# The MLP's first layer as three passes over rounded and residual operands, with w1 split on GpSimd

## The chip, the cores and the metric

The kernel runs on the 8 cores of one Trainium2 chip, in one launch. All cores run the same program; each computes 128 of the 1024 rows (four batches of 256). The metric is the device time of the slowest core, in microseconds. Before the change it was 149.67 us, the median of two runs (149.25 and 150.09).

## The reference, cut to what matters

Three attention layers and an MLP, in fp32, on x of 4 x 256 rows of width 256:

```
x = x + tanh(gate) * attention0(x, layernorm(ctx))          # 16 heads of 16
for l in (1, 2):                                            # 16 heads of 128
    h = layernorm_l(x)
    q, k, v = h @ wq + bq, ctx @ wk + bk, ctx @ wv + bv     # k, v get one bias row more
    x = x + softmax(q k^T / sqrt(128)) v @ wo + bo
h = layernorm_mlp(x)
x = x + gelu(h @ w_fc1 + b_fc1) @ w_fc2 + b_fc2             # 256 -> 1024 -> 256
```

The change is in `h @ w_fc1` alone. In the kernel w_fc1 is `w1`: 256 x 1024, kept as 128 partitions x 2 row blocks x 1024 columns, 1 MB.

## The kernel before, in words

**Forms of a product.** TensorE multiplies a stationary block of weights (128 x 128) by a streamed one. The kernel has two forms. A plain fp32 product is one `matmul`, and the trace has it as two records, each with its own weight load. The other form splits both operands into a rounded part H (type fp32r) and a residual L = full - H, and sums three products of rounded operands, H*H, H*L and L*H (`three_passes`, lines 271 to 273). Before the change it stands for the keys' and values' projections, the scores, the output projections and the MLP's second layer. Plain fp32 stands where 128 columns are streamed: the queries' projections (line 436), probabilities times values (line 608), and the MLP's first layer (line 694).

**Order.** Each engine runs its own list, written out by hand, and semaphores tie the lists together. TensorE's list is: projections for four heads at a time (a "quad", 8 in all), put between the scores, transposes and value products of pairs of heads (16 pairs). SyncE issues nearly all transfers; their place in its queue is by a step number (`later`), which is the pair during which they are due, and each waits for the buffers that it overwrites. GpSimd makes the residuals of the weights: wvL and wkL (line 1119), woL (line 1127), w2L (line 1164). ScalarE and VectorE make the H parts. `wv_raw`, `wk_raw` hold the raw weights of two quads, `wkH`, `wkL`, `wvH`, `wvL` the split ones of two quads.

**The tail.** After the last output product (line 619, plain fp32) VectorE takes the statistics of the norm from PSUM (lines 881 to 887) and writes the normed rows in two halves (line 892). TensorE, which in the meantime multiplies zeros (`keep_warm`, line 450), transposes each half (line 404) into pt_ps and a_ps. ScalarE applies scale and offset to the first half (line 866, by line 713) and VectorE to the second (line 1088), giving hT, 128 x 2 x 128. Then comes the first layer (lines 682 to 697): 8 column blocks f of w1 by 2 row blocks kt, so 16 products of 128 streamed columns, two blocks f to a PSUM bank; blocks 0 and 2 go first for kt = 0, so that kt = 1 is wanted later. Whenever a bank is complete, ScalarE applies GELU to its two blocks (line 870), VectorE rounds the pair (line 1094) and takes the residual (line 1096), and TensorE's second layer (lines 698 to 704) adds 3 x 8 products of 256 columns into o_ps. Before the first of them it waits for xb = o_ps + bias rows (line 1090), which reads the same bank. VectorE adds xb (line 1099), and the result leaves by DMA.

**w1.** SyncE loads it at step 7, after the first attention layer has ended (`load_w1`, line 350), into its own tile w1_s (line 210).

Of the kernel before, what the change touches and what calls it, by code (L numbers as in the profile page):

```python
# [18 lines left out]
F32R = mybir.dt.float32r  # L19
# [3 lines left out]
P = 128  # L23
# [4 lines left out]
KT = HID // P  # L28
# [19 lines left out]
QUADS = LAYERS * HEADS // QUAD  # L48
LQ = HEADS // QUAD
PAIRS = LAYERS * HEADS // 2  # L50
# [3 lines left out]
FF = 1024  # L54
# [83 lines left out]
def build_program(nc, x_rows, x_t, ctx_rows, ctx_t, mask_rows, cols, ident_in, w0q, w0k, w0v, w0o,  # L138
                  wv, wk, wq, wo, bv_rows, out_rows, w1, w2, out):
    with ExitStack() as ctx:  # L140
        def sb(name, shape, dt=F32, on=ctx):
            return on.enter_context(nc.sbuf_tensor(name, shape, dt))

        def sem(name):
            return ctx.enter_context(nc.semaphore(name))
# [8 lines left out]
        def ring_bank(item):  # L154
            return ring[RING_AT[item] % RING_BANKS]
# [6 lines left out]
        xn = sb("xn", [P, HID])  # L162
        zero, eps = sb("zero", [P, P]), sb("eps", [P, 1])
        hT = sb("hT", [P, KT, P])
        rows_b = sb("rows_b", [P, LAYERS + 1, HID])
        ln_st, ln_mv = sb("ln_st", [P, TT, 6]), sb("ln_mv", [P, TT, 2])
        ln_sd, ln_rstd = sb("ln_sd", [P, TT]), sb("ln_rstd", [P, TT])
# [39 lines left out]
        mask8, maskb = sb("mask8", [P, SEQ], U8, gated), sb("maskb", [P, SEQ], F32, gated)  # L207
        a0 = sb("a0", [P, NG0, P], F32, gated)
        gated.close()
        w1_s = sb("w1_s", [P, KT, FF])  # L210
        w2_s, w2H, w2L = sb("w2_s", [P, FT, HID]), sb("w2H", [P, FT, HID], F32R), sb("w2L", [P, FT, HID], F32R)

        gel = wq_raw[:, 0].rearrange("p (f q) -> p f q", q=P)
        gelH, gelL = [t[:, 0].rearrange("p k (f q) -> p (k f) q", q=P) for t in (wvH, wvL)]
        res = sb("res", [P, HID])
# [20 lines left out]

        ln_stat, ln_agg, ln_dev, ln_rs, ln_xn, ln_tr, ln_aff = [
            sem(n) for n in ("ln_stat", "ln_agg", "ln_dev", "ln_rs", "ln_xn", "ln_tr", "ln_aff")]
        consts, last_aff = sem("consts"), sem("last_aff")

        q0_mm, q0m_hi, q0m_lo, k0_mm, k0_hi, k0_lo, v0_mm, v0_zero, v0_cp = [
            sem(n) for n in ("q0_mm", "q0m_hi", "q0m_lo", "k0_mm", "k0_hi", "k0_lo",
# [62 lines left out]
        def flat(ap):  # L305
            return ap.rearrange("p a b -> p (a b)")
# [4 lines left out]
        @block.sync  # L311
        def _(sp):
            def load_wv(n):
                if n >= 2:
                    sp.wait_ge(wv_hi[(n - 2) % WSLOTS], split_count(n - 2, 2))
                    sp.wait_ge(wv_lo[(n - 2) % WSLOTS], split_count(n - 2, 2))
                sp.dma_start(wv_raw[:, n % 2, :], wv[n]).then_inc(d_wv[n % 2], 16)

            def load_wk(n):
                if n >= 2:  # L320
                    sp.wait_ge(wk_hi[(n - 2) % WSLOTS], split_count(n - 2, 2))
                    sp.wait_ge(wk_lo[(n - 2) % WSLOTS], split_count(n - 2, 2))
                sp.dma_start(wk_raw[:, n % 2, :], wk[n]).then_inc(d_wk[n % 2], 16)

            def load_beta(n):
                if n >= 2:
                    sp.wait_ge(v_add, TT * (n - 2) + TT)
                if n == 1:
                    sp.wait_ge(d_rows_out, 16)
                src = beta_rows[n]  # L330
                spread = bass.AP(tensor=src.tensor, offset=src.offset, ap=[[QW, COPIES], [0, P // COPIES], [1, QW]])
                sp.dma_start(beta[:, n % 2, :], spread).then_inc(d_beta[n % 2], 16)

            def load_wq(n):
                if n >= 2:
                    sp.wait_ge(q_mm, 2 * (n - 2) + 2)
                sp.dma_start(wq_raw[:, n % 2, :], wq[n]).then_inc(d_wq[n % 2], 16)

            def load_wo(n, h):
                if n >= 2:  # L340
                    sp.wait_ge(wo_hi, 2 * (n - 2) + h + 1)
                    sp.wait_ge(wo_lo, 2 * (n - 2) + h + 1)
                sp.dma_start(half(wo_raw[:, n % 2], h), half(wo[n], h)).then_inc(d_wo[n % 2][h], 16)


            def load_rows():
                sp.dma_start(flat(rows_b[:, :, :]), bass.AP(tensor=out_rows.tensor, offset=out_rows.offset,
                                                            ap=[[0, P], [1, (LAYERS + 1) * HID]])).then_inc(d_rows, 16)

            def load_w1():  # L350
                sp.wait_ge(x_add, 1)
                sp.dma_start(flat(w1_s[:, :, :]), w1).then_inc(d_w1, 16)

            def load_w2():
                sp.wait_ge(x_add, 1)
                sp.dma_start(flat(w2_s[:, :, :]), w2).then_inc(d_w2, 16)

            sp.dma_start(flat(c_rows[:, :, :]), ctx_rows).then_inc(d_crows, 16)
            sp.dma_start(x[:, :], x_rows).then_inc(d_x, 16)
            sp.dma_start(flat(w0q_s[:, :, :]), w0q).then_inc(d_w0q, 16)  # L360
            sp.dma_start(prm[:, :], cols).then_inc(d_prm, 16)
            sp.dma_start(flat(w0k_s[:, :, :]), w0k).then_inc(d_w0k, 16)
            sp.dma_start(mask8[:, :], mask_rows).then_inc(d_mask, 16)
            sp.dma_start(flat(w0v_s[:, :, :]), w0v).then_inc(d_w0v, 16)
            load_wv(0)
            load_wk(0)
            load_wv(1)
            sp.dma_start(flat(w0o_s[:, :, :]), w0o).then_inc(d_w0o, 16)
            load_wk(1)
            load_beta(1)  # L370

            done_at = {item[:2]: step for step in sorted(POOL_LO) for item in POOL_LO[step]}
            later = [(max(2 * (n - 2) + h, n + h - 2), load_wo, n, h) for n in range(1, QUADS) for h in range(2)]
            for n in range(2, QUADS):
                later += [(done_at[V, n - 2], load_wv, n), (BETA_AT[n], load_beta, n),
                          (done_at[K, n - 2], load_wk, n), (2 * (n - 2) - 1, load_wq, n)]
            later += [(-8, load_wq, 0), (-6, load_wq, 1), (-5, load_wo, 0, 0), (-5, load_wo, 0, 1)]
            later += [(5, load_w2), (7, load_w1), (-4.5, load_rows)]
            for step, load, *quad in sorted(later, key=lambda entry: entry[0]):
                load(*quad)  # L380
            sp.wait_ge(f2_add, 1)
            sp.dma_start(out, res[:, :]).then_inc(d_out, 16)
            sp.wait_ge(d_out, 16)
# [3 lines left out]
        def _(pe):  # L387
# [291 lines left out]
            keep_warm(9)  # L679
            last_transposes()  # L680
            keep_warm(1)
            pe.wait_ge(d_w1, 16)

            first_two = [(0, 0), (2, 0), (0, 1), (2, 1)]
            for f, kt in first_two + [(f, kt) for f in (1, 3, 4, 5, 6, 7) for kt in range(KT)]:
                i, j = f // 2, f % 2
                if j == 0 and kt == 0:
                    take_bank(("F", i))
                if f == 0:
                    if kt == 0:  # L690
                        pe.wait_ge(ln_aff, KT * (NORMS - 1) + 1)
                    else:
                        pe.wait_ge(last_aff, 1)
                mm = pe.matmul(ring_bank(("F", i))[:, j * P:(j + 1) * P], w1_s[:, kt, f * P:(f + 1) * P], hT[:, kt, :],  # L694
                               start=kt == 0, stop=kt == KT - 1)
                if j == 1 and kt == KT - 1:
                    mm.then_inc(f1_mm, 1)
            pe.wait_ge(w2_lo, W2_PARTS)
            pe.wait_ge(xb_add, LAYERS + 1)
            for f in range(FT):  # L700
# [7 lines left out]
        def _(act):  # L708
# [154 lines left out]

            load_table(ACT.Sqrt, 2 * NORMS - 2)
            norm_deviation(NORMS - 1)
            norm_affine(NORMS - 1, 0, hT[:, 0, :], pt_ps[:, 0:P])
            load_table(ACT.Gelu, 2 * NORMS - 1)
            for f in range(FT):
                act.wait_ge(f1_mm, f // 2 + 1)
# [5 lines left out]
        def _(dve):  # L875
# [158 lines left out]
            for l in range(LAYERS):  # L1034
# [14 lines left out]
                for p in range(first, min(last + 2, PAIRS - 2)):  # L1049
# [16 lines left out]
                    if p == last + 1:  # L1066
# [18 lines left out]

            dve.wait_ge(ln_tr, NORMS + 1)
            c = C_LN + (NORMS - 1) * 2 * KT + 1
            dve.tensor_scalar(hT[:, 1, :], a_ps[:, 0:P], prm[:, c:c + 1], prm[:, c + KT:c + KT + 1],
                              ALU.mult, ALU.add).then_inc(last_aff, 1)
            dve.tensor_tensor(xb[:, :], o_ps[:, 0:HID], rows_b[:, LAYERS, :], ALU.add).then_inc(xb_add, 1)  # L1090
            for i in range(FT // 2):
                f = slice(2 * i, 2 * i + 2)
# [10 lines left out]
        def _(pool):  # L1103
# [49 lines left out]
            for l in range(LAYERS):  # L1153
                for p in range(l * LP, (l + 1) * LP):
                    if p < PAIRS - 1:
                        split_wo_lo(p // 2, p % 2)
                    if p % LP == 0:
                        pool.wait_ge(x_add, l + 1)
                        pool.tensor_tensor(xb[:, :], x[:, :], rows_b[:, l, :], ALU.add).then_inc(xb_add, 1)
                    splits_lo(p)  # L1160
                    if W2_AT <= p < W2_AT + W2_PARTS:
                        i = p - W2_AT
                        pool.wait_ge(w2_hi, i + 1)
                        pool.tensor_tensor(w2_part(w2L, i), w2_part(w2_s, i), as_f32(w2_part(w2H, i)),
                                           ALU.subtract).then_inc(w2_lo, 1)
                    if p % 2 == 1 and VSLOTS <= p // 2 + VSLOTS < QUADS:
                        key_bias(p // 2 + VSLOTS)


# ---- launch: the inputs laid out for the program, the cores' rows joined  # L1170
# [66 lines left out]
```

## Time and profile before

| | us |
|---|---|
| median of two runs | 149.67 |
| the profiled execution | 149.55 |
| its span, first to last instruction of the slowest core (core 6) | 147.8 |
| spans of all cores | 145.5 to 147.8 |
| TensorE busy | 140.5 (95%) |
| VectorE / ScalarE / GpSimd busy | 104.5 / 102.3 / 72.1 |

How to read it: times are in us from the first instruction on core 6. PE is a TensorE matmul and PEld a weight load (which overlaps PE), DVE is VectorE, ACT ScalarE, POOL GpSimd, SP SyncE; a q behind the name is the engine's queue. A matmul's duration contains the time through the array, 0.27 us or more; what it costs in a stream of matmuls is the distance of the starts. Tiles are shown by their memory: the MLP's GELU values lie in the wq_raw memory and their split parts in the wvH and wvL memory, and w1 and w2 are both shown as w_s.

### The profile page before, as it was taken

To read this page: it belongs to the slowest core of one execution; us is meant where nothing else is said; L and a number is where in the kernel's file an instruction comes from. 1 tells how busy PE (TensorE), PEld (TensorE's weight loads), DVE (VectorE), ACT (ScalarE), POOL (GpSimd) and SP (SyncE) were. 2 spreads that over 40 slices of the span, in tenths; PEclk is the share of its full clock that TensorE was granted. 3 is DMA by queue.
4 is the path that set the end of the run, shared out by engine and by line. 5 is a ranking of instruction groups with operands and counts; after the bars stand their busy time and mean duration, and the time that the engine had idled before them with its cause. 6 is when DMAs were issued, how large, how long until landed. Compare 5 with 4: busy or idle time off the path is not lost.

```text
span 147.8 us, 3291 instructions; the slowest of 8 cores (145.5 to 147.8 us)
## 1 busy us (share of the span) xinstructions
PE 140.5 (95%) x1084; PEld 126.7 (86%) x1084; DVE 104.5 (71%) x331; ACT 102.3 (69%) x278; POOL 72.1 (49%) x78
## 2 busy tenths in 40 slices
PE   7799599999999999999999999999999999999992
PEld 7655488778779999999999998998999999979892
DVE  2773857787565598968778956558989999843471
ACT  4662957997877589879767855855888667636650
POOL 5300883688360059848797950005869965300000
PEclk9999999999999999999999999999999999999999
DMA  4999465497799069985945972004867200000001
GB/s 120 195 271 350 164 163 202 101 342 183 239 328 239 29 242 230 230 279 176 326 116 186 301 254 92 0 4 155 343 157 207 71 0 0 4 0 0 4 0 35
DMA packets 8545, 23.43 MB, mean 159 GB/s; under 512 B 1032, under 2 KB 1416, under 8 KB 8272
## 3 DMA queue, kind: packets, MB, share of 16 engines
q1 hardware_dynamic: 8440, 23.05, 51.6%
q10 hardware_dynamic: 88, 0.16, 0.4%
q8 instruction: 9, 0.15, 0.4%
q14 instruction: 8, 0.07, 0.1%
HBM read 22.95 MB, written 0.26 MB: 157 GB/s over the span
## 4 chain that ended last, share of the span: by engine, by line
PE 65%; ACT 10%; DVE 7%; DMA 6%; issue 6%; SPq 2%; POOL 1%; ACTq 0%; DVEq 0%
PE ring L436 9%; PE a_ps L608 8%; PE ring L271 8%; PE ring L273 7%; PE ring L272 7%; DMA wv_raw<-wv 6%; PE pt_ps L513 5%; ACT pr L746 5%; DVE pr L906 3%; PE o_ps L271 3%; PE o_ps L273 3%; PE o_ps L272 3%; PE ring L694 3%; PE sc L273 2%; PE sc L271 2%
## 5 line engine op out<-in xcount | busy, mean ns | idle before, releaser
L1127 POOL TENSOR_TENSOR woL<-wo_raw,woH 128x512 fp32r<-128x512 f32 x15 | 19.3, 1283 | 26.3 <-DVE woH L949 26.3
L1119 POOL TENSOR_TENSOR wvL<-wv_raw,wvH 128x512 fp32r<-128x512 f32 x15 | 19.7, 1324 | 13.6 <-ACT wvH L737 13.6
L1119 POOL TENSOR_TENSOR wkL<-wk_raw,wkH 128x512 fp32r<-128x512 f32 x16 | 20.9, 1324 | 6.8 <-ACT wkH L737 6.7
L906 DVE TENSOR_SCALAR_CACHE_REDUCE pr<-pr,rs 128x256 f32<-128x256 f32 x48 | 21.1, 478 | 0.8
L271 PE MATMUL ring<-ctxH,wkH 128*128 128x256 f32 x64 | 19.0, 298 | 0.0
L272 PE MATMUL ring<-ctxL,wkH 128*128 128x256 f32 x64 | 17.8, 279 | 0.0
L273 PE MATMUL ring<-ctxH,wkL 128*128 128x256 f32 x64 | 17.8, 279 | 0.0
L746 ACT ACTIVATE pr<-sc,nb 128x257 f32<-128x257 f32 x32 | 14.9, 477 | 4.1 <-DVE nb L899 3.9
L754 ACT ACTIVATE pt<-pt_ps 128x512 f32<-128x512 f32 x24 | 14.3, 594 | 4.7 <-PE pt_ps L513 4.5
L436 PE MATMUL ring<-hT,wq_raw 128*128 128x128 f32 x128 | 16.9, 275 | 0.0
L925 DVE SCALAR_TENSOR_TENSOR kL<-ring,kH 128x512 fp32r<-128x512 f32 x16 | 11.0, 690 | 7.5 <-ACT kH L761 7.5
L608 PE MATMUL a_ps<-pt,v 128*128 128x128 f32 x120 | 16.0, 276 | 0.0
L436 PEld LDWEIGHTS ring<-hT,wq_raw 128*128 128x128 f32 x128 | 15.7, 191 | 0.2
L513 PE MATMUL pt_ps<-ident,pr 128*128 128x128 f32 x96 | 15.0, 278 | 0.5 <-DVE pr L906 0.2
L271 PE MATMUL ring<-wvH,ctxH 128*128 128x512 f32 x32 | 13.8, 431 | 1.7 <-POOL wvL L1119 1.7
L781 ACT ACTIVATE aH<-a_ps,prm 128x128 fp32r<-128x128 f32 x30 | 9.4, 365 | 8.5 <-PE a_ps L608 8.4
L608 PEld LDWEIGHTS a_ps<-pt,v 128*128 128x128 f32 x120 | 14.7, 191 | 0.3 <-issue 0.2
L513 PEld LDWEIGHTS pt_ps<-ident,pr 128*128 128x128 f32 x96 | 10.7, 141 | 3.1 <-DVE pr L906 2.3
L942 DVE SCALAR_TENSOR_TENSOR aL<-a_ps,prm,aH 128x128 fp32r<-128x128 f32 x30 | 9.1, 345 | 6.0 <-ACT aH L781 5.9
L272 PE MATMUL ring<-wvL,ctxH 128*128 128x512 f32 x32 | 12.6, 395 | 0.0
L273 PE MATMUL ring<-wvH,ctxL 128*128 128x512 f32 x32 | 12.6, 395 | 0.0
L918 DVE TENSOR_TENSOR v<-ring,beta 128x512 f32<-128x512 f32 x16 | 10.9, 686 | 2.0 <-PE ring L273 2.0
(139 smaller groups left out, 373.9 us busy)
## 6 DMA issues: line engine op xcount, KB each, us to landing
wv_raw<-wv SPq DMA_DIRECT2D x8, 512.0 KB, 6.5
wk_raw<-wk SPq DMA_DIRECT2D x8, 512.0 KB, 5.9
wq_raw<-wq SPq DMA_DIRECT2D x8, 512.0 KB, 6.5
wo_raw<-wo SPq DMA_DIRECT2D x16, 256.0 KB, 5.2
w_s<-w SPq DMA_DIRECT2D x2, 1024.0 KB, 8.4
beta<-beta_rows SPq DMA_DIRECT2D x7, 256.0 KB
w0o_s<-w0o SPq DMA_DIRECT2D x1, 512.0 KB, 12.3
rows_b<-out_rows SPq DMA_DIRECT2D x1, 384.0 KB, 8.1
```

Source lines behind the costliest of these rows:

```text
L271: pe.matmul(dst, lhs[0], rhs[0], start=first, stop=False)
L272: pe.matmul(dst, lhs[0], rhs[1], start=False, stop=False)
L273: return pe.matmul(dst, lhs[1], rhs[0], start=False, stop=last)
L436: mm = pe.matmul(dst[:, h * P:(h + 1) * P], wq_raw[:, n % 2, c:c + HD], hT[:, kt, :], start=kt == 0, stop=kt == KT - 1)
L513: mm = pe.transpose(pt_ps[:, c:c + P], pr[:, s % 2, h, tt * P:(tt + 1) * P], ident[:, :])
L608: mm = pe.matmul(heads_bank(p, h), v[:, n % VSLOTS, tt, hh * HD:(hh + 1) * HD], pt[:, (G0 + p) % PT_SLOTS, (h * TT + tt) * P:(h * TT + tt ...
L746: e = act.activation(pr[:, s % 2, h, 0:width], src[:, h, 0:width], ACT.Exp, bias=nb[:, s % 2, h:h + 1], scale=scale, accum_out=sm[:, s % 2 ...
L754: act.activation(pt[:, s % PT_SLOTS, :], pt_ps[:, :], ACT.Copy).then_inc(pt_cp, 1)
L906: t = dve.tensor_scalar(pr[:, s % 2, h, 0:SEQ], pr[:, s % 2, h, 0:SEQ], rs[:, s % 2, h:h + 1], None, ALU.mult, ALU.add, accum_out=told[:, ...
L925: dve.scalar_tensor_tensor(kL[:, n % VSLOTS, hh:hh + 2, 0:SEQ], ring_bank((K, p))[:, :].rearrange("p (h t) -> p h t", h=2), SCALE, as_f32( ...
L1119: pool.tensor_tensor(half(flat(lo[:, n % WSLOTS]), h), half(raw[:, n % 2, :], h), as_f32(half(flat(hi[:, n % WSLOTS]), h)), ALU.subtract). ...
L1127: pool.tensor_tensor(half(flat(woL[:, n % 2]), h), half(wo_raw[:, n % 2], h), as_f32(half(flat(woH[:, n % 2]), h)), ALU.subtract).then_inc ...
```

## The change

The three-pass form is put in place of plain fp32 for the first layer.

- TensorE: 48 products of rounded operands instead of 16 fp32 ones. For blocks f = 0 and 2 the two products with hTH come first (kt = 0, then 1), then the product with hTL for each kt; the other blocks run all three products of both kt in turn. The wait for the transfer becomes a wait for the four residual parts of w1.
- Rows: ScalarE writes hTH[0] instead of hT[0]; VectorE writes hTH[1], then both full halves again, and subtracts twice.
- w1: its own tile is gone. It is loaded into the wv_raw memory, once the values' weights of the last two quads are split, and GpSimd copies (rounds) and subtracts it in four parts of 128 x 512 into the memory of wkH and wkL, at the end of its list.

```diff
@@ tiles
+        hTH, hTL = sb("hTH", [P, KT, P], F32R), sb("hTL", [P, KT, P], F32R)
-        w1_s = sb("w1_s", [P, KT, FF])
+        w1_raw = wv_raw[:, :, :].rearrange("p a b -> p (a b)")
+        w1H, w1L = [t[:, :, :, :].rearrange("p w k q -> p (w k q)") for t in (wkH, wkL)]
@@ SyncE
             def load_w1():
-                sp.wait_ge(x_add, 1)
-                sp.dma_start(flat(w1_s[:, :, :]), w1).then_inc(d_w1, 16)
+                for n in (QUADS - 2, QUADS - 1):
+                    sp.wait_ge(wv_hi[n % WSLOTS], split_count(n, 2))
+                    sp.wait_ge(wv_lo[n % WSLOTS], split_count(n, 2))
+                sp.dma_start(w1_raw, w1).then_inc(d_w1, 16)
-            later += [(5, load_w2), (7, load_w1), (-4.5, load_rows)]
+            later += [(5, load_w2), (done_at[V, QUADS - 1], load_w1), (-4.5, load_rows)]
@@ TensorE
-            pe.wait_ge(d_w1, 16)
-
-            first_two = [(0, 0), (2, 0), (0, 1), (2, 1)]
-            for f, kt in first_two + [(f, kt) for f in (1, 3, 4, 5, 6, 7) for kt in range(KT)]:
+            pe.wait_ge(w1_lo, KT * FF // 512)
+
+            def first_layer(f, kt, passes, first, last):
                 i, j = f // 2, f % 2
-                if j == 0 and kt == 0:
+                if j == 0 and first:
                     take_bank(("F", i))
-                if f == 0:
-                    if kt == 0:
-                        pe.wait_ge(ln_aff, KT * (NORMS - 1) + 1)
-                    else:
-                        pe.wait_ge(last_aff, 1)
-                mm = pe.matmul(ring_bank(("F", i))[:, j * P:(j + 1) * P], w1_s[:, kt, f * P:(f + 1) * P], hT[:, kt, :],
-                               start=kt == 0, stop=kt == KT - 1)
-                if j == 1 and kt == KT - 1:
+                for n, (w, h) in enumerate(passes):
+                    c = kt * FF + f * P
+                    mm = pe.matmul(ring_bank(("F", i))[:, j * P:(j + 1) * P], w[:, c:c + P], h[:, kt, :],
+                                   start=first and n == 0, stop=last and n == len(passes) - 1)
+                if j == 1 and last:
                     mm.then_inc(f1_mm, 1)
+
+            rounded, rest = [(w1H, hTH), (w1L, hTH)], [(w1H, hTL)]
+            for kt in range(KT):
+                if kt == 0:
+                    pe.wait_ge(ln_aff, KT * (NORMS - 1) + 1)
+                else:
+                    pe.wait_ge(last_aff, 1)
+                for f in (0, 2):
+                    first_layer(f, kt, rounded, kt == 0, False)
+            for kt in range(KT):
+                pe.wait_ge(last_lo, kt + 1)
+                for f in (0, 2):
+                    first_layer(f, kt, rest, False, kt == KT - 1)
+            for f in (1, 3, 4, 5, 6, 7):
+                for kt in range(KT):
+                    first_layer(f, kt, rounded + rest, kt == 0, kt == KT - 1)
@@ ScalarE
-            norm_affine(NORMS - 1, 0, hT[:, 0, :], pt_ps[:, 0:P])
+            norm_affine(NORMS - 1, 0, hTH[:, 0, :], pt_ps[:, 0:P])
@@ VectorE
+            dve.tensor_scalar(hTH[:, 1, :], a_ps[:, 0:P], prm[:, c:c + 1], prm[:, c + KT:c + KT + 1],
+                              ALU.mult, ALU.add).then_inc(last_aff, 1)
+            dve.wait_ge(ln_aff, KT * (NORMS - 1) + 1)
+            dve.tensor_scalar(hT[:, 0, :], pt_ps[:, 0:P], prm[:, c - 1:c], prm[:, c + KT - 1:c + KT],
+                              ALU.mult, ALU.add).then_inc(last_full, 1)
             dve.tensor_scalar(hT[:, 1, :], a_ps[:, 0:P], prm[:, c:c + 1], prm[:, c + KT:c + KT + 1],
-                              ALU.mult, ALU.add).then_inc(last_aff, 1)
+                              ALU.mult, ALU.add).then_inc(last_full, 1)
+            for kt in range(KT):
+                dve.wait_ge(last_full, kt + 1)
+                if kt == 1:
+                    dve.wait_ge(last_aff, 1)
+                dve.tensor_tensor(hTL[:, kt, :], hT[:, kt, :], as_f32(hTH[:, kt, :]), ALU.subtract).then_inc(last_lo, 1)
             dve.tensor_tensor(xb[:, :], o_ps[:, 0:HID], rows_b[:, LAYERS, :], ALU.add).then_inc(xb_add, 1)
@@ GpSimd, at the end of its list
+            pool.wait_ge(d_w1, 16)
+            pool.wait_ge(k_mm, PAIRS)
+            for i in range(KT * FF // 512):
+                pool.tensor_copy(half(w1H, i), half(w1_raw, i)).then_inc(w1_hi, 1)
+                pool.wait_ge(w1_hi, i + 1)
+                pool.tensor_tensor(half(w1L, i), half(w1_raw, i), as_f32(half(w1H, i)), ALU.subtract).then_inc(w1_lo, 1)
```

## Rows read from the trace of the kernel before

**Rows 1.** The page: busy time, then the span in 40 slices.

```profile
PE 140.5 (95%) x1084; PEld 126.7 (86%) x1084; DVE 104.5 (71%) x331; ACT 102.3 (69%) x278; POOL 72.1 (49%) x78
PEclk9999999999999999999999999999999999999999
DMA  4999465497799069985945972004867200000001
```

**Rows 2.** The chain that ended last, tail: start us, us, what.

```profile
137.78 0.47 ACT hT L713
138.25 0.14 issue
138.38 3.81 PE ring L694 x32
...
145.18 0.42 DVE res L1099
```

**Rows 3.** Timeline, all engines, tail: start us, us, engine, line, operation, tiles.

```profile
134.50 1.13 PE L619 MATMUL o_ps<-wo_raw,a_last 128*128 128x256 f32 x4
136.87 0.73 DVE L892 TENSOR_SCALAR xn<-o_ps,ln_mv,ln_rstd 128x128 f32<-128x128 f32 x2
138.03 0.41 DVE L1088 TENSOR_SCALAR hT<-a_ps,prm 128x128 f32<-128x128 f32 x1 [0.42 <-PE a_ps L404]
138.35 0.41 DVE L1090 TENSOR_TENSOR xb<-o_ps,rows_b 128x256 f32<-128x256 f32 x1
140.00 1.14 ACT L870 ACTIVATE wq_raw<-ring,prm 128x128 f32<-128x128 f32 x4 [0.24 <-PE ring L694]
140.65 0.29 DVE L1094 CAST wvH<-wq_raw 128x256 fp32r<-128x256 f32 x1 [1.88 <-ACT wq_raw L870]
140.98 0.42 DVE L1096 TENSOR_TENSOR wvL<-wq_raw,wvH 128x256 fp32r<-128x256 f32 x1
141.95 0.37 PE L271 MATMUL o_ps<-w2H,wvH 128*128 128x256 f32 x1
142.23 0.63 ACT L870 ACTIVATE wq_raw<-ring,prm 128x128 f32<-128x128 f32 x2 [0.27 <-PE ring L694]
143.22 0.43 DVE L1096 TENSOR_TENSOR wvL<-wq_raw,wvH 128x256 fp32r<-128x256 f32 x1
```

**Rows 4.** Timeline, TensorE: products of rounded operands, 256 and 512 columns.

```profile
119.16 0.28 PE L272 MATMUL ring<-ctxL,wkH 128*128 128x256 f32 x1
120.30 0.28 PE L273 MATMUL ring<-ctxH,wkL 128*128 128x256 f32 x1
128.22 0.39 PE L271 MATMUL ring<-wvH,ctxH 128*128 128x512 f32 x1
128.46 0.39 PE L272 MATMUL ring<-wvL,ctxH 128*128 128x512 f32 x1
```

**Rows 5.** Weight loads by line: ns min/median/max, first and last start.

```profile
L694 PEld LDWEIGHTS ring<-hT,w_s x32: 186/192/192, 138.4 to 141.8; 128*128 128x128 f32 x32
L272 PEld LDWEIGHTS ring<-ctxL,wkH x64: 187/188/192, 20.8 to 120.1; 128*128 128x128 f32 x64
L543 PEld LDWEIGHTS a_ps<-pt,v0p x64: 106/109/110, 22.9 to 40.7; 128*32 128x32 f32 x64
L513 PEld LDWEIGHTS pt_ps<-ident,pr x96: 137/141/145, 17.6 to 130.7; 128*128 128x128 f32 x96
```

**Rows 6.** Timeline, GpSimd from 113 us, and its memset by line.

```profile
113.25 1.30 POOL L1127 TENSOR_TENSOR woL<-wo_raw,woH 128x512 fp32r<-128x512 f32 x1
114.50 1.47 POOL L1119 TENSOR_TENSOR wvL<-wv_raw,wvH 128x512 fp32r<-128x512 f32 x1
125.97 1.28 POOL L1127 TENSOR_TENSOR woL<-wo_raw,woH 128x512 fp32r<-128x512 f32 x1 [0.94 <-DVE woH L949]
L1133 POOL MEMSET v0p<- 128x1024 f32 x1 | 1.0, 951 | 0.0
```

**Rows 7.** Timeline of SyncE's queue, and the landing of both w transfers.

```profile
99.50 0.43 SPq L352 DMA_DIRECT2D w_s<-w  x1
109.62 5.33 SPq L343 DMA_DIRECT2D wo_raw<-wo  x2
DMA to landing us min/median/max: 7.6/8.4/9.1
```

**Rows 8.** VectorE beside GpSimd: a cast in the timeline, then two lines' durations.

```profile
113.32 1.50 DVE L1065 CAST w2H<-w_s 128x512 fp32r<-128x512 f32 x1
L906 DVE TENSOR_SCALAR_CACHE_REDUCE pr<-pr,rs x48: 475/478/481, 16.1 to 129.9; 128x256 f32<-128x256 f32 x48
L1018 DVE TENSOR_TENSOR wvL<-wv_raw,wvH 128x512 fp32r<-128x512 f32 x1 | 0.7, 691 | 1.5 <-ACT wvH L737 1.5
```

More of the change, by code:

```diff
@@ L238, in build_program @@
             sem(n) for n in ("ln_stat", "ln_agg", "ln_dev", "ln_rs", "ln_xn", "ln_tr", "ln_aff")]
-        consts, last_aff = sem("consts"), sem("last_aff")
+        consts, last_aff, last_full, last_lo = [sem(n) for n in ("consts", "last_aff", "last_full", "last_lo")]
+        w1_hi, w1_lo = sem("w1_hi"), sem("w1_lo")
         q0_mm, q0m_hi, q0m_lo, k0_mm, k0_hi, k0_lo, v0_mm, v0_zero, v0_cp = [
```

## The prediction

> **What bounds the kernel now.** I read the page's header and busy shares first: TensorE 95% busy, with the clock granted in full in all slices [rows 1]. So what counts is TensorE's order of work. The chain of waits of the last 15 us then says what each step of the tail waits for [rows 2]: one wait on ScalarE's hT (0.47 us), 32 records of line 694 (3.81 us), the second layer's records 0.12 us apart, and `res` on VectorE. From 138.38 us on TensorE never stops: the last record of line 694 ends at 142.19 (138.38 + 3.81, so it starts near 141.9), and the second layer starts at 141.95 [rows 3]. ScalarE and VectorE run behind it with room: the last pair of GELUs ends at 142.86, its residual at 143.65 (143.22 + 0.43), and the record that needs it is number 19 of the second layer, at about 144.2. GpSimd has nothing after 127.25 [rows 6]. The first layer is thus on the path with its whole length, from 138.38 to 141.95, 3.57 us (141.95 - 138.38).
>
> **Sum: the products.** Before: 16 fp32 products, each two records [rows 2], 32 x 0.1116 = 3.57 us. After: 48 products of rounded operands, which make one record each where the trace has such products (line 271 with 128x256: 64 records for 64 products). The price of one with 128 columns stands in no row; all rounded products here have 256 columns or more. Bounds: 256 columns at full clock come every 0.114 us (119.16 to 120.30, ten steps), 0.12 in the second layer [rows 4]. If the streamed columns set the pace, 128 would be half, 0.057 us; the array does take 0.235 for 512 columns [rows 4], twice the 0.114 of 256. If a product of rounded operands this narrow ran as a full fp32 one, it would be two records, 0.223 us. In between lies the load of the weights, and the rows speak for that: a load of 128x128 takes 191 ns for fp32 and 188 for rounded operands, a load of 128x32 takes 109 [rows 5]. That is 82 ns for 96 columns, 0.85 ns a column, so 128 columns need about 0.109 us, whatever is streamed past them. Every product has another weight block (w1H and w1L in turn), so each pays it. I take 0.114 us, the nearest rounded row: 48 x 0.114 = 5.47 us, **+1.90 us**.
>
> **A rule against that.** The rows show the same load time for fp32 and rounded weights, 0.19 us, while the transposes load in 0.14 [rows 5]. The Trainium skill ("TensorE: Matmul & The Clock Gate", section on back-to-back issue gap) gives about 81 ns for each pair of load and 128-column matmul, and its section on Fast Weight Load has it on for 128 weights of a type that is not FP32. By 81 ns, called an estimate, the products would take 48 x 0.081 = 3.9 us instead of 5.47. The equal load times speak against a fast load of rounded weights.
>
> **The rows' residuals (VectorE).** Before, VectorE makes hT's second half from 138.03 to 138.44 and then xb [rows 3]. After: hTH[1] (same place), hT[0], hT[1], two subtractions, then xb. Successive 128x128 operations that read PSUM start 0.33 us apart (two xn in 0.73) [rows 3], so hT[0] starts at 138.36 (ScalarE's hTH[0] ends at 138.24, in time), hT[1] at 138.69. A subtraction of 128x256 takes 0.425 [rows 3]; 128x512 takes 0.69 [rows 8], so a column costs 1.04 ns and 128x128 takes 0.29. So hTL[0] is ready at about 139.4 and hTL[1] at 139.65, and TensorE has them 0.12 later (as hT at 138.24 lets it start at 138.38 [rows 2]). By then it has issued its 8 rounded products: 138.38 + 8 x 0.114 = 139.29. It stalls to about 139.5, **+0.2**, and the second residual comes as the first two products end. Bounds: 0, if TensorE is slower than that; 0.5, if each operation waits for the whole 0.41 of the one before. xb ends near 140.1 and is wanted only by the second layer: nothing. ScalarE's affine only changes its destination: nothing.
>
> **GELUs.** The first pair is now ready after 18 products: 138.38 + 17 x 0.114 + 0.2 + 0.28 (a record's length) + 0.11 = 140.9 against 140.00. Then it is TensorE's pace again. The first layer ends at 138.38 + 5.47 + 0.2 = 144.05. The last pair is read from 144.3, its residual is ready at 144.3 + (143.65 - 142.23) = 145.7 [rows 3]; record 19 of the second layer comes at 144.05 + 18 x 0.12 = 146.2. Hidden with 0.5 us to spare.
>
> **The weights' halves (GpSimd).** Four copies and four subtractions after its last woL (ends 127.25), each with a wait on its own semaphore. Subtraction: 1.28 us, up to 1.47 beside other work [rows 6]. A copy of 128x512 is in no row: below, a memset of 128x1024 takes 0.95, so 512 columns not under 0.5; above, it reads one operand fewer than the subtraction, 1.28. I take 0.8, nearer the memset, since that too has no second operand. 4 x (0.8 + 1.28 + 0.15) = 8.9, end at **136.2**. Bounds 4 x (0.5 + 1.28 + 0.1) = 7.5 to 4 x (1.28 + 1.47 + 0.15) = 11.6: 134.8 to 138.9. TensorE asks at about 138.25. So nothing, at most +0.6; the cover is the tail of attention and the last norm. The Trainium skill ("GPSIMD Engine Reference", section on elementwise work) has one pass over 512 elements at 769 ns; with it the end would be an estimated 136.1.
>
> **The transfer.** w1 was issued at 99.5 and landed 7.6 us later [rows 7]. Now SyncE waits until the values' weights of the last two quads are split, the last at 114.50 + 1.47 = 115.97 [rows 6]. Ahead of it in the queue stands the last wo load, issued by 114.95 [rows 7]: no new wait there. Behind it stands only the output. Issue near 116.1, landing by 125 at the slowest of the two w loads (9.1), 2 us before GpSimd is free; the DMA engines are idle there. The wait on the last key projection (over by 120.6 [rows 4]) is past as well. The 1 MB taken out of 99 to 108 relieves transfers for which no wait of the chain is seen there: nothing. Lines 206 to 214 only rename storage.
>
> **Beside VectorE.** A cast that started at 113.32 took 1.50 instead of 0.42 while GpSimd's subtraction ran until 114.55 [rows 6, 8]. After 127.3 VectorE has no cast until 140.65, and its normalisations keep 0.475 to 0.481 us across the run with GpSimd busy or not [rows 8]: nothing.
>
> Sum: +1.90 + 0.2 = **+2.1 us**. The profiled execution took 149.55 (span 147.8), 0.12 below the median of the two runs: 149.55 + 2.1 = 151.65, 149.67 + 2.1 = 151.8, and I say **151.7**.
>
> **Rivals.**
> A, weight loads pace the products (0.109 to 0.13): +1.9 to +2.9, as above. **0.62.**
> B, columns pace them (0.057), or the skill's 81 ns. Even then nothing is won: TensorE has issued 8 products by 138.9 and waits for hTL until 139.5; with 0.057 the first pair of GELUs comes at about 140.35 instead of 140.00, eight GELUs at 0.285 and VectorE's 0.67 a pair [rows 3] let the second layer begin no sooner than 141.85. So 0 us; at 81 ns, 139.5 + 40 x 0.081 = 142.7, +0.8. Time 149.6 to 150.5. For: the pace of 512 columns against 256 [rows 4]. Against: the equal load times. **0.14.**
> C, a narrow rounded product runs in two records or four passes (0.223): 48 x 0.223 = 10.7, +7.1 and 0.2: 156.9. For: no rounded product under 256 columns exists here, 128-column ones all are plain fp32, and an fp32 record of 256 columns costs 0.24 us ((1.13 - 0.405) / 3 [rows 3]), twice a rounded one. It would show as 96 records or as one of 0.22. **0.12.** A milder form, the load of weights hidden only in part behind 53 ns of streaming (0.14 to 0.19): +3.3 to +5.7, about 154. **0.05.**
> D, GpSimd or the transfer is late, so that the wait on w1_lo decides, from an end after 138.25: +2.1 plus 0.6 to 2, about 153. Its place is the wait ahead of the first product; it decides if a copy costs over 1.3 us, or 1.1 beside subtractions of 1.47. **0.05.**
> E, faster. The point would be the transfer moved out of 99 to 108; it must win over 5 us to outweigh the rest, or the products must cost less than B and the residuals nothing, where the GELU chain leaves 0.1. About 146. **0.02.** The change does what it says; its product order is plain in the code.
>
> **Numbers.** A measurement of this kernel can tell about 2%, 3.0 us: 146.7 to 152.7. Slower by more: C with its milder form, 0.17, half of D and a sliver of A above 0.133 a product, 0.03 together: 0.20. Faster 0.02. Within: 0.78. The range takes A and B, most of D: 149.6 to 153.4; left out are C and the far ends, 0.2.
>
> **What would show it.** Line 694's successor: 48 records, first starts 0.11 apart (A), 0.06 (B), or 96 or 0.22 (C). First start at 138.4, otherwise D; a gap of about 0.2 after the eighth; first GELU near 140.9; second layer from 144.0; GpSimd's last subtraction before 137. A gap at the second layer's records would say that the GELU chain is short of cover. The prediction is wrong if the narrow product's price is not that of its weights.

## The result and the profile after

The changed kernel took 151.24 us (median of 23 runs) against 149.29 us for the kernel before (22 runs, taken anew). The ratio is 1.0116 with a 95% interval of 1.0083 to 1.0148, so 1.7 us slower, between 1.2 and 2.2. The interval excludes 1, and the size is under the 2% that the prediction takes a measurement of this kernel to tell. Ratios here and below leave out runs in which the chip was disturbed.

The page of the changed kernel (busy time, then TensorE's clock in 40 slices):

```profile
span 148.6 us, 3339 instructions; the slowest of 8 cores (147.2 to 148.6 us)
PE 143.4 (96%) x1100; PEld 129.4 (87%) x1100; DVE 106.2 (71%) x335; ACT 102.7 (69%) x278; POOL 79.5 (53%) x86
PEclk9999999999999999999999999999999999999999
```

TensorE has 16 records more than in [rows 1], GpSimd 8 and VectorE 4, and the clock is still granted in full. The same by line (count, ns min/median/max, first and last start):

```profile
L441 PE MATMUL ring<-hT,wq_raw x128: 270/275/347, 46.2 to 120.1; 128*128 128x128 f32 x128
L695 PE MATMUL ring<-hTH,wkH x16: 274/275/301, 137.3 to 142.5; 128*128 128x128 f32 x16
...
L695 PE MATMUL ring<-hTL,wkH x16: 274/275/327, 138.3 to 142.7; 128*128 128x128 f32 x16
L695 PEld LDWEIGHTS ring<-hTL,wkH x16: 186/192/192, 138.3 to 142.7; 128*128 128x128 f32 x16
```

Each of the three passes has 16 records for its 16 products (the one left out, w1L with hTH, too), of 0.27 us, and a load takes 192 ns as for fp32 [rows 5]. The timeline around the products (start us, us, engine, line, operation):

```profile
137.02 0.41 DVE L1105 TENSOR_SCALAR hTH<-a_ps,prm 128x128 fp32r<-128x128 f32 x1 [0.42 <-PE a_ps L409]
137.33 0.30 PE L695 MATMUL ring<-hTH,wkH 128*128 128x128 f32 x1
137.35 0.40 DVE L1108 TENSOR_SCALAR hT<-pt_ps,prm 128x128 f32<-128x128 f32 x1
137.67 0.40 DVE L1110 TENSOR_SCALAR hT<-a_ps,prm 128x128 f32<-128x128 f32 x1
137.99 0.48 DVE L1116 TENSOR_TENSOR hTL<-hT,hTH 128x128 fp32r<-128x128 f32 x2
138.14 0.27 PE L695 MATMUL ring<-hTH,wkL 128*128 128x128 f32 x1
138.32 0.67 PE L695 MATMUL ring<-hTL,wkH 128*128 128x128 f32 x4
138.82 0.28 PE L695 MATMUL ring<-hTH,wkH 128*128 128x128 f32 x1
139.69 1.30 ACT L887 ACTIVATE wq_raw<-ring,prm 128x128 f32<-128x128 f32 x4 [0.94 <-PE ring L695]
142.73 0.28 PE L695 MATMUL ring<-hTL,wkH 128*128 128x128 f32 x1
142.84 0.34 PE L274 MATMUL o_ps<-w2H,wvH 128*128 128x256 f32 x1
144.03 0.43 DVE L1123 TENSOR_TENSOR wvL<-wq_raw,wvH 128x256 fp32r<-128x256 f32 x1
146.04 0.42 DVE L1126 TENSOR_TENSOR res<-o_ps,xb 128x256 f32<-128x256 f32 x1 [1.58 <-PE o_ps L276]
```

The first layer lasts from 137.33 to 142.84, 5.51 us, where it lasted 3.57 [rows 2, 3]: **+1.94 us**. The last 36 products come every 0.1117 us ((142.73 - 138.82) / 35). Between the eighth product and the first that needs a residual there are 0.18 us, so TensorE stands still for 0.07. From the first product to `res` it is 8.71 us against 6.80 (145.18 - 138.38 [rows 2]), +1.91. That is all of the measured +1.7 within its interval.

The profiled executions differ by less, 150.4 against 149.55. This one reached its first product 1.05 us earlier, 137.33 against 138.38. The lead was there at the start: the first query projection began at 46.2 here and at 47.4 before, and from it to the first product both need 91.0 to 91.1 us. The other cores need 91.0 to 91.2, and their first query projections lie between 45.0 and 46.8 in both executions. So the lead belongs to the start-up of the two executions, not to the change.

GpSimd's end (timeline; the four pairs are alike):

```profile
124.94 1.28 POOL L1154 TENSOR_TENSOR woL<-wo_raw,woH 128x512 fp32r<-128x512 f32 x1 [1.01 <-DVE woH L966]
126.17 0.61 POOL L1198 CAST wkH<-wv_raw 128x512 fp32r<-128x512 f32 x1
126.86 1.30 POOL L1200 TENSOR_TENSOR wkL<-wv_raw,wkH 128x512 fp32r<-128x512 f32 x1
132.61 1.28 POOL L1200 TENSOR_TENSOR wkL<-wv_raw,wkH 128x512 fp32r<-128x512 f32 x1
```

It starts without a wait for the transfer (issued at 114.97, landed 5.9 us later) and is done at 133.89, 3.4 us before the first product.

### The profile page after: what moved, and what is told of

It reads as the page before. It is cut to its first block, busy times and chain, and to the rows that moved or that the text cites. A ratio compares the mean times of both kernels' runs of the same rounds, so it can differ in the third digit from the quotient of the medians.

```text
span 148.6 us, 3339 instructions; the slowest of 8 cores (147.2 to 148.6 us)
## 1 busy us (share of the span) xinstructions
PE 143.4 (96%) x1100; PEld 129.4 (87%) x1100; DVE 106.2 (71%) x335; ACT 102.7 (69%) x278; POOL 79.5 (53%) x86
## 4 chain that ended last, share of the span: by engine, by line
PE 70%; ACT 9%; DVE 7%; issue 6%; DMA 4%; SPq 2%; ACTq 0%; DVEq 0%
PE ring L441 8%; PE a_ps L613 8%; PE ring L274 8%; PE ring L276 7%; PE ring L275 7%; PE pt_ps L518 6%; ACT pr L763 5%; DMA w0v_s<-w0v 4%; PE ring L695 4%; DVE pr L923 3%; PE o_ps L274 3%; PE o_ps L276 3%; PE o_ps L275 3%; PE sc L276 2%; PE sc L274 2%
```

## The experiments

**What sets the price of a narrow rounded product.** The theory was the load of its weights; the rivals were the streamed columns, and a fixed price for an instruction. Two kernels halve one operand each. The diff shows the two operands alone; the part of the PSUM bank that is written shrinks with them, and half of the layer's result is left out.

```diff
-  w[:, c:c + P], h[:, kt, :]          # after: 128 weight columns, 128 streamed
+  w[:, c:c + P], h[:, kt, 0:64]       # stream64
+  w[:, c:c + 64], h[:, kt, :]         # weights64
```

> The changed kernel, with only 64 of the 128 rows streamed in each of the 48 products of the first layer (the other 64 rows' result is left out); the weight blocks stay 128x128. If the load of the weights paces the products (my theory), their starts stay 0.111 us apart and the layer takes 5.4 to 5.6 us from its first start to the second layer's. If the streamed columns set it (two cycles a column for a narrow rounded product), the distance falls to about 0.056 us. If it is a fixed price for each instruction, 0.111 as well: the next kernel tells that apart.

> The changed kernel, with weight blocks of 64 columns instead of 128 in the 48 products (half of the layer's results are left out); 128 rows are streamed as before. Load of the weights as the pace: a load of 64 columns costs about 64 x 0.85 = 0.055 us, so the starts move to 0.055 to 0.07 apart (the streamed columns then set 0.053 at least). Streamed columns at two cycles each, or a fixed price for each instruction: 0.111 as before. The loads' own duration should fall from 191 to about 137 ns.

Timeline, TensorE, of the kernel that streams 64:

```profile
140.03 0.28 PE L695 MATMUL ring<-hTH,wkH 128*128 128x64 f32 x1
140.14 0.28 PE L695 MATMUL ring<-hTH,wkL 128*128 128x64 f32 x1
140.25 0.28 PE L695 MATMUL ring<-hTL,wkH 128*128 128x64 f32 x1
```

and of the kernel that loads 64, with a row by line for its loads:

```profile
138.86 0.54 PE L695 MATMUL ring<-hTL,wkH 128*64 128x128 f32 x4 [0.33 <-DVE hTL L1116]
139.24 0.22 PE L695 MATMUL ring<-hTH,wkH 128*64 128x128 f32 x1
139.30 0.22 PE L695 MATMUL ring<-hTH,wkL 128*64 128x128 f32 x1
139.36 0.22 PE L695 MATMUL ring<-hTL,wkH 128*64 128x128 f32 x1
141.40 0.33 PE L274 MATMUL o_ps<-w2H,wvH 128*128 128x256 f32 x1
...
L695 PEld LDWEIGHTS ring<-hTH,wkL x16: 134/135/138, 137.9 to 141.2; 128*64 128x64 f32 x16
```

Half the streamed columns change nothing (0.11 us apart at full clock, 31 products from 140.03 to 143.38), half the weight columns nearly halve the distance (0.06) and take the load from 192 to 135 ns. A price by the streamed columns would have moved the first kernel and not the second, a fixed price neither. So it is the load, and neither rival. In the second kernel the clock was full and the layer still took 3.53 us (137.87 to 141.40), within 0.04 of the 3.57 of fp32: 8 products were out by 138.37 and TensorE then waited for the residuals until 138.86. Its one run took 148.96 us beside 148.53 of the kernel before.

The kernel that streams 64 came out at 154.72 us beside 148.53, which its products' price does not explain. The clock does (table by stage of its slowest core; behind the length of a stage stand the busy times of PE, PEld, DVE, ACT and POOL with their counts, then PEclk, the DMA share and GB/s):

```profile
138.50:143.20 4.70, 4.63 (x41) 4.61 (x41) 2.90 (x10) 3.02 (x8) 0.00 (x0) 1.00 0.02 3
143.30:144.60 1.30, 1.30 (x9) 1.30 (x9) 0.72 (x2) 0.23 (x1) 0.00 (x0) 0.54 0.00 0
144.70:147.00 2.30, 2.30 (x12) 2.30 (x12) 0.72 (x2) 0.62 (x2) 0.00 (x0) 0.50 0.00 0
```

Some 4.8 us after the first product (143.38 - 138.57) the granted clock fell from 1.00 to 0.50, 1.2 GHz. On the other cores it fell in the same layer, 2.9 to 5.0 us after the first product, and never before it. The expected layer length of at most 5.6 us was missed for that reason: 6.1 (138.57 to 144.64). All 8 cores show a mean clock of 0.967 to 0.978. The distance of 0.11 is read at full clock. It is one run; why streaming 64 columns brings the clock down is not shown.

**Is the fp32 form bound by the same load?** The same two cuts in the kernel before:

> The kernel before, with only 64 of the 128 rows streamed in each of its 16 fp32 products (32 records; the other rows' result is left out). If the load of the weights paces the narrow fp32 records too, the starts stay 0.111 us apart and the layer at 3.57 us. If they are bound by two cycles for each fp32 column alone, 0.056 and 1.8 us.

> The kernel before, with weight blocks of 64 columns in its 16 fp32 products (half of the layer's results are left out), 128 rows streamed. A 256-column fp32 record costs 0.24 us, so columns cost two cycles each and 128 of them 0.107: I expect the starts to stay at 0.111, since here load and columns cost the same. If only the load counts, 0.06.

The 32 records with 64 streamed columns and with 64 weight columns (timeline of each kernel):

```profile
137.40 3.76 PE L694 MATMUL ring<-hT,w_s 128*128 128x64 f32 x32 [0.17 <-ACT hT L713]
140.97 0.36 PE L271 MATMUL o_ps<-w2H,wvH 128*128 128x256 f32 x1
```

```profile
141.71 3.68 PE L694 MATMUL ring<-hT,w_s 128*64 128x128 f32 x32 [0.17 <-ACT hT L713]
145.32 0.39 PE L271 MATMUL o_ps<-w2H,wvH 128*128 128x256 f32 x1
```

3.57 and 3.61 us: neither cut helps, as expected of both. The reading that fits is that at 128 by 128 an fp32 record is held by its load and by its columns at the same price: a rounded product with a load as long is held at 0.1117, and an fp32 record of 256 columns costs 0.24, some twice as much as one of 128. No kernel halves both at once, and a fixed price of 0.11 for issuing an fp32 record would fit both cuts too. Against it stand fp32 records of the first attention layer in the kernel before, with 32 weight columns (timeline), of which 16 start within 0.4 us:

```profile
22.96 0.64 PE L543 MATMUL a_ps<-pt,v0p 128*32 128x128 f32 x16
```

Two records of 128 by 128, 0.223 us, thus stand against three loads, 0.335 us. The first kernel took 148.53 us, as much as the kernel before beside it; the second, at 152.95, had one core with its clock down between 11 and 23 us, at the start of the program, and only its tail is read here.

**Do the products alone carry the cost?** The fp32 form put back in the changed kernel; the wait for the rows' residuals goes with the products, all else is kept:

```diff
-            rounded, rest = [(w1H, hTH), (w1L, hTH)], [(w1H, hTL)]
+            rounded, rest = [(w1_raw, as_f32(hTH))], []
-            for kt in range(KT):
-                pe.wait_ge(last_lo, kt + 1)
-                ...                                  # and the two blocks' products with hTL
```

> The changed kernel with one part undone: the 16 fp32 products (32 records) take the place of the 48, over raw w1 and the rounded rows (so the rows' residuals are left out of the result); the transfer, GpSimd's splits and the wait for them, and VectorE's added work all stay, and the products no longer wait for the residuals. If the products and that wait are the whole cost: first start and layer length as in the kernel before (3.57 us), time equal to it within 0.3 us, ratio 1.00. If GpSimd's or VectorE's work or the moved transfer costs something elsewhere, ratio 1.005 to 1.012.

Measured 1.0031, interval 0.9988 to 1.0074. Its first layer is back at 3.56 us (timeline):

```profile
139.25 3.81 PE L695 MATMUL ring<-hTH,wv_raw 128*128 128x128 f32 x32
142.81 0.36 PE L274 MATMUL o_ps<-w2H,wvH 128*128 128x256 f32 x1
```

Its first product comes later than the 138.38 of the kernel before, which the expectation did not have. But this core had lost 1.1 us before its last query projection at 122.1, so before GpSimd turns to w1, and six of the other seven cores need 90.9 to 91.2 us from the first query projection to the first product, as in both other kernels (the seventh 91.5). So GpSimd's splits, the moved transfer and VectorE's added operations cost nothing that this measurement can tell; up to 0.7% stays open.

**The moved transfer alone**, in the kernel before:

```diff
-                sp.wait_ge(x_add, 1)
+                for n in (QUADS - 2, QUADS - 1):
+                    sp.wait_ge(wv_hi[n % WSLOTS], split_count(n, 2))
+                    sp.wait_ge(wv_lo[n % WSLOTS], split_count(n, 2))
...
-            later += [(5, load_w2), (7, load_w1), (-4.5, load_rows)]
+            later += [(5, load_w2), (done_at[V, QUADS - 1], load_w1), (-4.5, load_rows)]
```

> The kernel before with one part of the change alone: w1 is loaded only after the values' weights of the last quads are split, as in the changed kernel, but into its own tile. If the transfer's place is indifferent (my theory), ratio 1.000 within 0.3%. If moving it out of the busy stretch at 99 to 108 us relieved the wo and wq loads, it would be faster, ratio under 0.997, and the time from the second layer's first query projection to the MLP's first product would be shorter.

Measured 1.000, interval 0.997 to 1.003. The way from the first query projection to the first product stays at 91.1 to 91.2 us on all cores. So the place of the transfer is indifferent, within 0.3%.

**How deep GpSimd's cover is.** Three of the four parts are split twice:

```diff
+            for i in range(3):
+                pool.tensor_copy(half(w1H, i), half(w1_raw, i)).then_inc(w1_hi, 1)
+                pool.wait_ge(w1_hi, i + 1)
+                pool.tensor_tensor(half(w1L, i), ...).then_inc(w1_extra, 1)
+                pool.wait_ge(w1_extra, i + 1)
...                                              # in the loop over all four parts
-                pool.wait_ge(w1_hi, i + 1)
+                pool.wait_ge(w1_hi, i + 4)
```

> The changed kernel with three of the four copy-and-subtract pairs on GpSimd done twice, 3 x 1.93 = 5.8 us more. In the changed kernel they end at 133.9 and the first product starts at 137.3. So 3.4 us of cover is used up and the rest shows: first product about 5.8 - 3.4 = 2.4 us later, ratio 1.028 against the kernel before. If the cover were not real (a contention with VectorE, or another wait that hides it), the whole 5.8 us or nothing would show.

Measured 1.0683, interval 1.0637 to 1.0728: 10.2 us over the kernel before where a ratio of 1.028 would be 4.2, and 8.5 over the changed kernel (10.2 - 1.7), not 2.4. The wait alone was 3.1 us, where 2.4 was expected. What was missed is what the standing still does (timeline, then the stages of its slowest core):

```profile
138.49 0.95 POOL L1203 CAST wkH<-wv_raw 128x512 fp32r<-128x512 f32 x1
138.49 0.48 DVE L1116 TENSOR_TENSOR hTL<-hT,hTH 128x128 fp32r<-128x128 f32 x2
140.84 0.47 PE L695 MATMUL ring<-hTH,wkH 128*128 128x128 f32 x1 [3.13 <-POOL wkL L1205]
141.11 0.41 PE L695 MATMUL ring<-hTH,wkL 128*128 128x128 f32 x1
...
134.90:137.70 2.80, 2.80 (x24) 2.44 (x22) 1.68 (x6) 1.26 (x4) 2.64 (x4) 1.00 0.00 0
137.70:140.80 3.10, 0.01 (x1) 0.00 (x0) 1.61 (x6) 1.52 (x3) 3.01 (x3) 0.81 0.00 0
140.80:151.10 10.30, 10.26 (x48) 10.26 (x49) 2.16 (x6) 1.87 (x6) 0.00 (x0) 0.50 0.01 2
151.10:153.10 2.00, 2.00 (x11) 2.00 (x11) 0.72 (x2) 0.62 (x2) 0.00 (x0) 0.50 0.00 0
153.30:155.00 1.70, 1.70 (x16) 1.66 (x14) 0.00 (x0) 0.00 (x0) 0.00 (x0) 1.00 0.00 0
```

TensorE has nothing to do for 3.1 us, the clock is at 0.50 when it resumes, and stays there for the whole first layer and half of the second. The products are 0.213 us apart instead of 0.1117, and the layer takes 10.3 us instead of 5.5. So the price of a late feeder here is its lateness and then 4.8 us more in this layer, and about 1 in the second (some 10 products at 0.213 instead of 0.12), together 8.9 by this core's trace. The cover is real, and it has a cliff behind it.

**Fewer passes, and the stall.** Two passes have as many loads as the fp32 form:

```diff
-            rounded, rest = [(w1H, hTH), (w1L, hTH)], [(w1H, hTL)]
+            rounded, rest = [(w1H, hTH)], [(w1H, hTL)]
```

> The changed kernel without the products of w1L with hTH (that term is left out of the result): 32 products, as many records as fp32 has. Load pace: 32 x 0.1117 = 3.57 us plus a longer stall, since only four products are there to be done before the first residual: 137.33 + 4 x 0.1117 = 137.78 against 138.32, so 0.5 us; the layer takes 4.1 us and the kernel is 0.5 us over the kernel before, ratio 1.003. If the distance of the starts were set by anything that three passes share (0.17 for a group), the layer would keep over 5 us.

The trace of this kernel is as expected: the layer takes 4.17 us (138.18 to 142.35 on core 7), with a stall of 0.36 us before the first product with hTL (TensorE's rows of that timeline):

```profile
138.18 0.63 PE L695 MATMUL ring<-hTH,wkH 128*128 128x128 f32 x4
139.17 0.66 PE L695 MATMUL ring<-hTL,wkH 128*128 128x128 f32 x4 [0.36 <-DVE hTL L1116]
142.35 0.33 PE L274 MATMUL o_ps<-w2H,wvH 128*128 128x256 f32 x1
```

But the ratio was 1.0143 (1.0072 to 1.0213), too much. In three of its four runs some cores had a mean clock of 0.977 and spans of 149.6 to 151.0 us; none of the 23 runs of the kernel before beside it shows that value (three have a core at 0.965 or 0.966). So the stall was filled with two products of zeros (`keep_warm(2)` ahead of the wait for the residuals), and then the unfilled kernel was run once more:

> The kernel with two passes (no products of w1L with hTH, that term is left out), and two products of zeros (4 records) after the first four, where TensorE stood still until the residuals. In the runs with two passes some cores had a granted clock of 0.977 and a span 3 us longer, and the ratio was 1.014 instead of the 1.003 that its trace gives. If the standing still brings the clock down on these cores, filling it gives 1.003 and no core at 0.977; if the lower clock has nothing to do with it, 0.977 shows again and the ratio stays above 1.01.

> The kernel with two passes once more, with nothing in the gap (the products of w1L with hTH are left out). If standing still for half a microsecond before the residuals puts the clock at risk, some cores show 0.977 again, with the fall in the tail of their trace, and the ratio is again above the 1.005 of the filled variant; if the first 1.014 was chance, the ratio is 1.003 to 1.006 and no core is at 0.977.

Filled: 1.0050 (1.0009 to 1.0092), and no core at 0.977 in 10 runs. Unfilled again: 1.0078 (1.0035 to 1.0121), with a core at 0.977 in 2 of 10 runs. Together it is 5 of 14 against 0 of 10 (and 0 of 24 for the changed kernel, whose stall is 0.07 us). That fits standing still as what puts the clock at risk, and no more than fits. The first four runs were on another chip than the rest; on the same chip it is 2 of 10 against 0 of 10. A run of the kernel before, of 14 beside the repetition, has a core at 0.975, with no such stall. Neither of the two traces of the unfilled kernel has a core at 0.977. On none of their 16 cores did the clock fall at the stall or behind it, up to the last product, and the one core with a lower mean (0.986) lost it between 7 and 11 us. The intervals overlap too.

**The stall of the changed kernel.** A third column block is put ahead of the residuals, `for f in (0, 2, 4)`:

> The changed kernel with three column blocks instead of two (0, 2 and 4) in the part that runs before the residuals of the rows: 12 products are there to be done, 12 x 0.1117 = 1.34 us, past the 0.99 us after which the residual was there. The gap of 0.07 us after the eighth product goes; the first GELU can start 6 products later or so less the gap. The last product comes 0.05 to 0.1 us earlier, ratio 1.011. If the stall had been a real part of the cost (0.2 us or more), 1.009 or less; the trace tells that.

The layer takes 5.38 us (137.65 to 143.03) instead of 5.51, and after the twelfth product, at 138.90, the next starts at 139.01: no gap. The ratio, 1.0125 with 1.0031 to 1.022, can't show 0.13 us. The stall was a small part.

```profile
139.01 0.83 PE L695 MATMUL ring<-hTL,wkH 128*128 128x128 f32 x6
```

**Two halves on one load.** hTH and hTL lie side by side in one tile, and each weight block is loaded once for both. The halves of the result are not added, and w1L is multiplied with hTL too:

```diff
-  ...[:, j * P:(j + 1) * P], w[:, c:c + P], h[:, kt, :]
+  ...[:, j * 2 * P:(j + 1) * 2 * P], w[:, c:c + P], hTHL[:, kt, :, :].rearrange("p a b -> p (a b)")
```

> The changed kernel with hTH and hTL side by side as 256 streamed columns: 32 products (w1H and w1L, each times both) in place of 48, each with one weight load; the two halves of the result are not added, so the term with hTL is left out. All products wait for the residuals, with four products of zeros before. Price by the load of the weights (or by 256 columns): starts 0.114 us apart, the layer 3.65 us instead of 5.5; it starts about 1.0 us later. Together 0.8 to 0.9 us less than the changed kernel and 1.1 more than the kernel before, ratio 1.007. If a second half of columns cost as much as a product of its own, the layer would take 7 us and the ratio would be 1.03.

TensorE's rows on core 2 (timeline):

```profile
136.48 0.33 PE L410 MATMUL a_ps<-ident,xn 128*128 128x128 f32 x1
138.35 0.36 PE L696 MATMUL ring<-hTHL,wkH 128*128 128x256 f32 x1 [0.43 <-DVE hTHL L1114]
138.55 0.28 PE L696 MATMUL ring<-hTHL,wkL 128*128 128x256 f32 x1
...
142.27 0.28 PE L275 MATMUL o_ps<-w2H,wvH 128*128 128x256 f32 x1
```

The mechanism holds: twice the streamed columns on two thirds of the loads take 3.92 us instead of 5.51. The sizes were off. The distance is 0.120 us, not 0.114, and the start is 1.87 us after the second transpose's, 1.2 us later than in the changed kernel (137.33 - 136.66 = 0.67). So the gain over the changed kernel is 0.4 us by the trace, and the kernel before stays ahead by 1.5. The measured ratio, 1.0189 (1.0078 to 1.03), rests on two runs and doesn't tell it from the changed kernel.

No version was found that beats the kernel before.

## Why the prediction was right, and where its sizes were off

- **The bound.** TensorE's order of work in the tail was the path, before and after. The layer grew by 1.94 us and the way to `res` by 1.91.
- **The products.** One record each, paced by a weight load of some 0.11 us whatever is streamed: confirmed by the two halvings. The term was mis-sized slightly. The chosen 0.114 was that of the nearest rounded row, and the measured 0.1117 is that of the fp32 records, about halfway between it and the 0.109 that the loads' rows had given. 48 x 0.1117 - 3.57 = +1.79, where +1.90 was foretold.
- **The residuals.** VectorE's order came as written: operations 0.32 us apart, hTL complete 1.14 us after the first product (138.47 - 137.33), where 1.27 was foretold. The stall was to be 0.2; the layer's length above 48 x 0.1117 is 0.15, of which 0.07 is the gap after the eighth product.
- **GELUs.** The first at 2.36 us after the first product (foretold 2.5). The last residual is ready at 144.46, and the record that needs it comes at about 145.05 (143.01 + 17 x 0.12): 0.6 us of cover (0.5).
- **GpSimd.** A copy was taken at 0.8 and costs 0.61; the work took 7.7 us from 126.2, not 8.9. Hidden either way. The 769 ns for 512 elements of the Trainium skill ("GPSIMD Engine Reference", section on elementwise work) are above what this copy took.
- **The transfer.** Issued at 114.97 (foretold 116.1) and landed by 120.9 (foretold 125). It cost nothing, as the kernel with it alone shows (1.000); with that, rival E's point, a gain from moving it, falls too.
- **Rival B** (streamed columns, or about 81 ns for a pair) fell with the kernel that streams 64. The Trainium skill's figure for the pair ("TensorE: Matmul & The Clock Gate", back-to-back issue gap) was not reached by rounded fp32 operands here: 0.1117 us. Its side argument, that cheaper products would win nothing, held: at 0.06 a product the layer took 3.53 us.
- **Rival C** (two records, or 0.22 for each) fell with the 48 records, and its milder form (0.14 to 0.19) with their distance of 0.1117; 0.213 appears only at half clock.
- **Rival D's** price was wrong. The prediction gave a late GpSimd plus 0.6 to 2 us and never asked for the clock. With 3.1 us of lateness the kernel lost 8.5 us on the changed one. It did not decide here, because the cover was 3.4 us.
- **The sum** was +2.1 us and 151.7; the ratio gives +1.7 and the median of the runs is 151.24.

## What to carry to other kernels

Where few columns are streamed for each weight block, count weight loads, not arithmetic: three passes of rounded operands are three loads of 0.11 us against two records of the same price for plain fp32, so the split form loses by half at 128 columns, though it wins at 256 (0.114 for each pass against 0.24 for each of two fp32 records). Work moved to an idle engine was free here, as it ended before it was asked for; measure that margin (here 3.4 us) against the point at which TensorE would stand still. Beyond it, the one lateness that was tried, 3.1 us, cost nearly three times itself (8.5 us), because of the clock. Whether half a microsecond of waiting on TensorE is worth filling with products of zeros stays open: 1.0050 filled, 1.0078 and 1.0143 unfilled.

## What the runs showed of the hardware that was not expected

- The price of a load follows TensorE's clock: 0.1117 us at the full clock of 2.4 GHz, 0.213 at 1.2 (LDWEIGHTS 333 ns instead of 192). At half clock it is 0.213 for 64 streamed columns as for 128 and for 256. The Trainium skill ("TensorE: Matmul & The Clock Gate", section on LDWEIGHTS) has columns / 1.2 in ns, an estimated 107 for 128. The pace at full clock is near that, and at half clock it is twice it.
- After TensorE had stood still for 3.1 us the granted clock was 0.50, and it stayed so through more than 12 us (140.8 to 153.1) of uninterrupted products.
- It also fell to 0.50 without such a pause, 2.9 to 5.0 us after the first of the products that stream 64 columns for each load of 128, on all 8 cores of one run. The longest distance between two starts in that layer was 0.22 us on the slowest core, up to the fall.
- GpSimd copies 128x512 with rounding in 0.61 us, less than half of its subtraction (1.28); one such copy that ran beside VectorE's subtraction of two SBUF tiles took 0.95.
